# Symmetric pair sums at three quarters of the elements, two units per instruction, and a new order of the queues

**Trace summary.** How to read it: one execution, slowest core, us unless ns; L and a number is a source line. 1 busy time by engine, 2 the same in 40 slices (tenths; PEclk the granted TensorE clock), 3 DMA queues, 4 the chain that set the end, 5 groups by cost and what they waited for, 6 DMA issues and landing times.

```text
span 56.0 us, 1017 instructions
## 1 busy us (share of the span) xinstructions
PE 50.3 (90%) x336; PEld 28.7 (51%) x336; DVE 44.0 (79%) x79; ACT 34.6 (62%) x73; POOL 39.4 (70%) x30
## 2 busy tenths in 40 slices
PE   4999559999999999999999999999999999899500
PEld 2338359888873835616623233236643743599400
DVE  0020798999899879999998997999997886999800
ACT  0190713949841969769989975999977994140000
POOL 1000092775999999999999999999999999600000
PEclk9999999999999999999999999999999999999999
DMA  0568999600000000000000000000000310000592
GB/s 0 146 117 293 328 387 375 233 10 0 0 0 0 6 0 12 0 0 0 0 0 0 6 0 0 0 12 0 0 0 0 124 63 0 0 0 0 186 313 63
DMA packets 3684, 3.74 MB, mean 67 GB/s; under 512 B 352, under 2 KB 2912, under 8 KB 3680
## 3 DMA queue, kind: packets, MB, share of 16 engines
q1 hardware_dynamic: 3104, 3.23, 17.5%
q10 hardware_dynamic: 576, 0.46, 2.7%
HBM read 2.64 MB, written 1.05 MB: 66 GB/s over the span
## 4 chain that ended last, share of the span: by engine, by line
POOL 43%; PE 19%; DVE 12%; DMA 8%; POOLq 6%; issue 4%; SPq 1%; DVEq 0%
POOL pairs L281 36%; PE z_ps L691 13%; DMA x_sb<-xT_in 8%; POOLq L58 6%; POOL low L273 5%; DVE pair_sum L528 4%; PE lin_ps L731 3%; DVE y L576 2%; PE z_ps L756 2%; POOL uT L261 2%; DVE y L584 2%; DVE sum_ps L455 1%; POOL x2T L268 1%; DVE x L569 1%; PE z_ps L686 1%
## 5 line engine op out<-in xcount | busy, mean ns | idle before, releaser
L281 POOL TENSOR_TENSOR pairs<-aT 128x1024 f32<-128x1024 f32 x16 | 30.1, 1910 | 1.0 <-ACT aT L345 1.0
L357 ACT ACTIVATE h<-z_ps 128x512 f32<-128x512 f32 x41 | 21.7, 611 | 4.7 <-PE z_ps L763 2.5
L528 DVE TENSOR_REDUCE pair_sum<-pairs 128x32 f32<-128x1024 f32 x16 | 18.9, 1211 | 0.9 <-POOL pairs L281 0.9
L778 PE MATMUL sum_ps<-h,gather_sb 128*32 128x512 f32 x96 | 12.4, 602 | 0.0
L255 POOL TENSOR_TENSOR xq<-x_sb,qe 128x256 f32<-128x256 f32 (+1 forms) x5 | 3.9, 791 | 7.9 <-ACT qe L327 7.9
L691 PE MATMUL z_ps<-zT,wl_sb 128*128 128x256 f32 x24 | 5.7, 382 | 1.2 <-DVE zT L482 1.2
L759 PEld LDWEIGHTS z_ps<-high,pick_r 32*128 32x128 f32 x44 | 2.4, 181 | 7.8 <-ACT h L357 5.7
L678 PE MATMUL z_ps<-const-bfloat16-1.0 128*128 128x512 bf16 (+1 forms) x20 | 5.3, 440 | 0.8 <-PEq L927 0.8
L759 PE MATMUL z_ps<-high,pick_r 32*128 32x512 f32 x44 | 5.9, 495 | 0.0
L731 PE MATMUL lin_ps<-wl_sb,uT 128*128 128x256 f32 x24 | 5.9, 388 | 0.0
L691 PEld LDWEIGHTS z_ps<-zT,wl_sb 128*128 128x128 f32 x24 | 4.4, 190 | 2.0 <-issue 1.5
(11 more groups left out here) (57 smaller groups left out, 56.0 us busy)
## 6 DMA issues: line engine op xcount, KB each, us to landing
outT<-y SPq DMA_DIRECT2D x3, 256.0 KB, 2.3
wl_sb<-w_lin_in SPq DMA_DIRECT2D x2, 256.0 KB, 5.5
x_sb<-xT_in SPq DMA_DIRECT2D x2, 256.0 KB, 5.9
x_sb<-xT_in ACTq DMA_DIRECT2D x2, 128.0 KB, 5.3
x_sb<-xT_in SPq DMA_DIRECT2D x2, 128.0 KB, 5.1
pick_sb<-pick_in SPq DMA_DIRECT2D x1, 256.0 KB, 5.8
outT<-y SPq DMA_DIRECT2D x2, 128.0 KB, 2.4
wl_sb<-w_lin_in SPq DMA_DIRECT2D x1, 128.0 KB, 4.8
```

What stands on the lines that cost most here:

```text
L281: nc.gpsimd.tensor_tensor(pairs[:, n % SLOTS, :, :], rows.unsqueeze(2).to_broadcast([P, N, N]), rows.unsqueeze(1).to_broadcast([P, N, N]), ...
L357: nc.scalar.activation(h[:, k % RING * STRIPS + s, :], z_at(k, s)[:, :], ACT.Relu).then_inc(s_h_act, 1)
L528: nc.vector.tensor_reduce(pair_sum[:, n * N:(n + 1) * N], pairs[:, n % SLOTS, :, :], mybir.AxisListType.X, ALU.add, apply_absolute_value=T ...
L778: mm = nc.tensor.matmul(sum_ps[s * N:(s + 1) * N, :], gather_sb[:, c, :], h[:, k % RING * STRIPS + s, :], start=(c == 0), stop=(c == CHUNK ...
```

**Old kernel.**

| what | value |
| --- | --- |
| time, median of 3 runs | 57.71 us (57.61 to 57.77) |
| profiled execution, its own time | 58.04 us |
| its span | 56.0 us |
| PE busy | 50.3 us (90%) |
| DVE busy | 44.0 us (79%) |
| POOL busy | 39.4 us (70%) |
| ACT busy | 34.6 us (62%) |
| chain that ended last, share of POOL | 43% |
| granted clock of TensorE | full, in all 40 slices |

**Computes.**

```python
# layer 0
q_emb = relu(q @ W3 + b3)
x = x + relu(((32 * x + x.sum(axis=1, keepdims=True)) * q_emb[:, None, :]) @ W2 + b2)
# layer 1
qe = relu(q @ W3 + b3)
pairs = (x[:, :, None, :] + x[:, None, :, :]) * qe[:, None, None, :]
h = relu(einsum('nijd,de->nije', pairs, W1) + b1)
x = x + relu(h.sum(axis=2) @ W2 + b2)
```

**Patch.** POOL now writes, for two units at a time (a "twin"), the rows 0..31 against columns 16..31 (`pair_upper`, 1024 elements for both units) and rows 0..15 against columns 0..15 (`pair_lower`, 512 elements for both): 768 elements for each unit in place of 1024. VectorE gets the sums of items 16..31 by adding down the columns of the first block, and those of items 0..15 by adding along the rows of two blocks. The buffer holds 5 twins, where it held 8 units. The fixed orders of POOL, ACT, DVE and PE are new as well.

```diff
-SLOTS = 8
+SLOTS = 5
+HALF = N // 2
+BLOCKS = N + HALF
+TWINS = UNITS // 2
-ON_VECTOR = [(), (), (1,), (), (3,), (3,), (1, 2), (0,), (), (), (1,), ()]
+ON_VECTOR = [(), (0,), (), (1, 3), (1,), (), (0, 3), (0,), (), (), (), ()]
-        pairs = sb("pairs", [P, SLOTS, N, N])
+        pairs = sb("pairs", [P, SLOTS, 2, BLOCKS, HALF])
...
-            def pair(n):
-                rows = aT[:, n * N:(n + 1) * N]
-                pool.wait_ge(s_aT, n // GB + 1)
-                if n >= SLOTS:
-                    pool.wait_ge(s_pair_sum, n - SLOTS + 1)
-                nc.gpsimd.tensor_tensor(pairs[:, n % SLOTS, :, :],
-                                        rows.unsqueeze(2).to_broadcast([P, N, N]),
-                                        rows.unsqueeze(1).to_broadcast([P, N, N]),
-                                        ALU.add).then_inc(s_pair, 1)
+            def pair_block(n, at, rows, cols):
+
+                both = aT[:, 2 * n * N:2 * (n + 1) * N].rearrange("p (u i) -> p u i", u=2)
+                shape = [P, 2, rows.stop - rows.start, HALF]
+                return nc.gpsimd.tensor_tensor(pairs[:, n % SLOTS, :, at, :],
+                                               both[:, :, rows].unsqueeze(3).to_broadcast(shape),
+                                               both[:, :, cols].unsqueeze(2).to_broadcast(shape), ALU.add)
+
+            def pair_upper(n):
...
+                pair_block(n, slice(0, N), slice(0, N), slice(HALF, N)).then_inc(s_pair, 1)
+
+            def pair_lower(n):
...
+                pair_block(n, slice(N, BLOCKS), slice(0, HALF), slice(0, HALF)).then_inc(s_pair, 1)
...
-            def add_up(n):
-                dve.wait_ge(s_pair, n + 1)
-                nc.vector.tensor_reduce(pair_sum[:, n * N:(n + 1) * N], pairs[:, n % SLOTS, :, :],
+            def sums_of(n, rows):
+                return pair_sum[:, 2 * n * N:2 * (n + 1) * N].rearrange("p (u i) -> p u i", u=2)[:, :, rows]
+
+            def add_up_upper(n):
+
+                dve.wait_ge(s_pair, 2 * n + 1)
+                nc.vector.tensor_reduce(sums_of(n, slice(HALF, N)),
+                                        pairs[:, n % SLOTS, :, 0:N, :].rearrange("p u i j -> p u j i"),
                                         mybir.AxisListType.X, ALU.add,
+                                        apply_absolute_value=True).then_inc(s_pair_sum, 1)
+
+            def add_up_lower(n):
+
+                dve.wait_ge(s_pair, 2 * n + 2)
+                two = pairs[:, n % SLOTS, :, :, :].rearrange("p u (b i) j -> p u i b j", i=HALF)[:, :, :, 0::2, :]
+                nc.vector.tensor_reduce(sums_of(n, slice(0, HALF)), two, mybir.AxisListType.XY, ALU.add,
                                         apply_absolute_value=True).then_inc(s_pair_sum, 1)
...
             summed_half(0, 0)
+            first_mixed()
+            first_gated()
             summed_half(0, 1)
-            first_mixed()
+            summed_half(1, 0)
             gated_sum(0, 1)
-            first_gated()
-            summed_half(1, 0)
             summed_half(1, 1)
+            mixed(0, 1)
             gated_sum(1, 0)
-            mixed(0, 1)
...
-            add_up(12)
-            add_up(13)
-            add_up(14)
+            add_up_lower(5)
+            add_up_upper(6)
+            add_up_lower(6)
+            add_up_upper(7)
+            add_up_lower(7)
+            own_sum()
             with_self_end(0)
             with_self_end(1)
-            add_up(15)
-            own_sum()
             layer1(2, 0)
-            layer1_end(0)
             layer1(2, 1)
             layer1(OWN, 0)
             layer1(OWN, 1)
+            layer1_end(0)
             layer1_end(1)
...
-            turns(2)
-            lin2_own(0)
+            lin2_half(2, 0)
+            lin2_half(2, 1)
             sum_pairs(10)
             sum_pairs(11)
-            lin2_half(2, 0)
+            lin2_own(0)
             turns_end(0)
-            lin2_half(2, 1)
             turns_end(1)
+            lin2_own(1)
             lin2_end(0)
-            lin2_own(1)
             lin2_end(1)
```

More of the change, by code:

```diff
@@ L265, in own_sum @@
                 at = slice(k * GR, (k + 1) * GR)
-                pool.wait_ge(s_pair_sum, (k + 1) * GB)
+                pool.wait_ge(s_pair_sum, (k + 1) * TWINS)
                 pool.wait_ge(s_a_mix, 1)
@@ L274, in low_part @@
                                         ALU.subtract).then_inc(s_low[g], 1)
-            def pair(n):
-                rows = aT[:, n * N:(n + 1) * N]
-                pool.wait_ge(s_aT, n // GB + 1)
-                if n >= SLOTS:
-                    pool.wait_ge(s_pair_sum, n - SLOTS + 1)
-                nc.gpsimd.tensor_tensor(pairs[:, n % SLOTS, :, :],
-                                        rows.unsqueeze(2).to_broadcast([P, N, N]),
-                                        rows.unsqueeze(1).to_broadcast([P, N, N]),
-                                        ALU.add).then_inc(s_pair, 1)
+            def pair_block(n, at, rows, cols):
[5 more added lines that the diff above has]
+            def pair_upper(n):
+                pool.wait_ge(s_aT, 2 * n // GB + 1)
+                if n >= SLOTS:
+                    pool.wait_ge(s_pair_sum, 2 * (n - SLOTS + 1))
+                pair_block(n, slice(0, N), slice(0, N), slice(HALF, N)).then_inc(s_pair, 1)
+            def pair_lower(n):
+                pool.wait_ge(s_aT, 2 * n // GB + 1)
+                if n >= SLOTS:
+                    pool.wait_ge(s_pair_sum, 2 * (n - SLOTS + 1))
+                pair_block(n, slice(N, BLOCKS), slice(0, HALF), slice(0, HALF)).then_inc(s_pair, 1)
             gated(0, 1)
@@ L288, in _ @@
             gated(1, 1)
+            gated(2)
+            pair_upper(0)
             gated(3)
-            gated(2)
-            pair(0)
-            pair(1)
+            pair_lower(0)
             low_part(1)
-            pair(2)
-            pair(3)
+            pair_upper(1)
+            pair_lower(1)
+            pair_upper(2)
             gated1(3)
-            pair(4)
-            pair(5)
+            pair_lower(2)
             low_part(2)
-            pair(6)
+            pair_upper(3)
+            pair_lower(3)
             low_part(3)
[L302 to L307, removed]
-            own_sum(0)
-            pair(13)
-            pair(14)
-            pair(15)
+            pair_upper(4)
+            pair_lower(4)
+            own_sum(0)
+            pair_upper(5)
+            pair_lower(5)
+            pair_upper(6)
+            pair_lower(6)
+            pair_upper(7)
+            pair_lower(7)
         @block.scalar
@@ L375, in _ @@
             first()
+            gates(0)
+            shifted(1, 0)
             shifted(0, 0)
-            gates(0)
+            shifted(1, 1)
+            gates(1)
             shifted(0, 1)
-            gates(1)
-            shifted(1, 0)
+            own_rows(0)
+            own_rows(1)
+            shifted(3, 0)
+            shifted(3, 1)
             shifted1(0, 0)
-            shifted(1, 1)
-            shifted(3, 0)
             shifted(2, 0)
-            own_rows(0)
-            shifted1(1, 0)
             pick_parts()
             shifted(2, 1)
-            own_rows(1)
-            shifted(3, 1)
             high_part(1)
@@ L395, in _ @@
             cut(0, 3)
-            cut(1, 0)
             cut(1, 1)
             cut(1, 2)
-            shifted1(3, 0)
             cut(1, 3)
-            shifted1(2, 0)
             cut(2, 0)
+            cut(2, 1)
             cut(2, 2)
@@ L405, in _ @@
             high_part(2)
+            shifted1(1, 0)
             cut(3, 0)
-            shifted1(2, 1)
-            cut(3, 1)
             cut(3, 2)
-            cut(3, 3)
-            high_part(3)
+            shifted1(1, 1)
             cut(4, 0)
-            cut(4, 1)
             cut(4, 2)
+            cut(4, 3)
             cut(5, 0)
@@ L417, in _ @@
             cut(5, 2)
-            cut(6, 0)
-            cut(6, 3)
+            cut(5, 3)
+            shifted1(3, 0)
+            high_part(3)
+            cut(6, 1)
+            cut(6, 2)
+            shifted1(0, 1)
             cut(7, 1)
@@ L427, in _ @@
             cut(8, 3)
+            shifted1(3, 1)
             cut(9, 0)
@@ L430, in _ @@
             cut(9, 2)
-            shifted1(0, 1)
-            shifted1(1, 1)
+            shifted1(2, 0)
             cut(9, 3)
             cut(10, 0)
+            cut(10, 1)
+            turned(2)
             cut(10, 2)
@@ L440, in _ @@
             cut(11, 3)
-            turned(2)
-            shifted1(3, 1)
+            shifted1(2, 1)
             turned_end(0)
@@ L546, in own_sum @@
             def own_sum():
-                dve.wait_ge(s_pair_sum, UNITS)
+                dve.wait_ge(s_pair_sum, 2 * TWINS)
                 dve.wait_ge(s_x2T[OWN], 1)
@@ L623, in _ @@
             summed(3)
+            own_total()
+            gated_sum(3)
             rows(1)
-            gated_sum(3)
-            own_total()
             mixed(3)
             layer0(2, 0)
```

(60 more changed lines are left out.)

**After the run.** Run time went up by 4.5%.

The changed kernel takes 60.2 us (median of 4 runs, 59.93 to 60.46) against 57.67 us before; the ratio is 1.045, with an interval of 1.040 to 1.050. It is 2.5 us slower. The spans of the profiled executions are 58.7 and 56.0 us.

What follows compares the result with a forecast made beforehand. The prediction took the kernel as bound by PE's fixed queue, with POOL and DVE just keeping up. Gains of 0.3 + 0.1 + 0.1 + 0.2 = 0.7 us led to a forecast of 57.0 us, range 56.2 to 57.8.

Steps and rivals of the forecast that it cites:

- DVE still reads 16 times 1024 elements; I take 1.21 us each and no gain.: DVE's pair reductions: same count and elements as before, 1.21 us each, so no time gained on DVE.
- the strongest way to the other side: Strided column sums or two-block sums cost DVE 15% more (2.9 us), PE waits, about 58.4 us; chance of slower 0.16.
- two-block sums over two axes: DVE's sums over two axes, named beside column sums as possibly costing DVE 15% more.
- POOL's time: POOL's pair sums: 8 of 1024 elements and 8 of 512 take 23.0 us against 30.1, 7 us less.
- Bound by PE's fixed queue, with POOL and DVE just keeping up beside it.: Whole kernel: PE is busy in practically every slice from the seventh to the last linear layers, its work not reduced.
- a better filled tail: Wait of 0.8 us before `with_self_end` goes; PE had filled most of it, so 0.3 us gained.
- an earlier store: At the end, the own group's store leaves before the last parts, 0.1 us gained.
- an earlier start: First gated half no longer waits for the second of two sums, 0.38 us, perhaps 0.1 of it to PE.
- the good parts: Gains reaching the end: 0.3 tail, 0.1 store, 0.1 start, 0.2 short stalls, together 0.7 us.
- short stalls of PE: Between pair matmuls, PE's stalls for relus or POOL's low parts shrink, giving perhaps 0.2 us.
- The late sums at the end: `with_self_end` started 0.8 us after the last `sum_pairs`, behind a late pair reduction; with pairs ready early that wait goes.

**Why the prediction missed.**

The forecast was 57.0 us (56.2 to 57.8) and faster at 0.68; the kernel takes 60.2 us, 2.5 us slower than before (57.67).

**The main cause** is the access pattern of half of VectorE's pair reductions. To halve the symmetric work, the change sums items 16..31 down columns, with 64 bytes from element to element; such a reduction of 1024 float32 takes 1.90 us, one along rows 1.21 us. That is 5.6 us more on an engine that had only 2.8 us idle in the 35 us in which the pair sums are made. Work that TensorE waits for stands behind these reductions in VectorE's fixed queue, and TensorE's waits went from 0.2 to 2.6 us. With nothing changed but that the eight reductions read as many elements along memory (which leaves out the column sums), the changed kernel took 56.45 us: the step costs 3.75 us. With nothing changed in the old kernel but that eight of its sixteen reductions read down columns (128 bytes from element to element), it took 61.36 us against 57.58: 3.8 us again.

Point by point:

- **"DVE still reads 16 times 1024 elements; I take 1.21 us each and no gain."** This is the step that failed. Elements were counted, not how they lie. Column reads took 1.90 us with 64 bytes between elements, 1.96 us with 68, 1.99 us with 128, and 1.22 us with 8. Slower column reads were named as the strongest way to the other side, but at 15% on sixteen reductions (2.9 us of DVE time, 58.4 us); it was 58% on eight (5.6 us). The two-block sums over two axes, named beside them, took 1.21 us and cost nothing. The Trainium skill, page "Advanced Engine Details and Errata", section "SBUF Cachelines", says that SBUF has lines of 16 bytes and that at least two hits on a line are needed to hide the memory's latency. By that rule steps of 64, 68 and 128 bytes, one element to a line, should all pay and a step of 8 bytes should not, and the four runs agree; what is not shown is where between 8 and 64 bytes the price begins.
- **POOL's time: 23.0 us forecast, 23.3 us measured.** The forecast took half the time for half the elements. The half tables took 1.05 us rather than 0.96 us, so the time isn't quite proportional. Right but for that.
- **"Bound by PE's fixed queue, with POOL and DVE just keeping up beside it."** Right for the kernel before: with POOL's smaller tables and all reductions reading along memory, but the old queues, it took 57.16 us, so 6.8 us less on POOL gave 0.4 us. It stopped being so in the changed kernel, where DVE no longer kept up: 0.5 us idle in 37.5 us, and 46% of the chain of waits. The chain of waits had given POOL 43%; that share was where the chain happened to run while PE was just as full. It wasn't what POOL's work was worth.
- **The new order stands in the sum only as small gains (a better filled tail, an earlier store, an earlier start), and these depend on the short tables.** The new queues with the old pair work took 63.04 us, 5.5 us slower than before. PE waited 2.2 us for an operand that POOL makes between its tables (the low part of group 2), and 2.3 us for the last sums of group 3, which now stand behind all pair reductions on VectorE; POOL's last table came 2.7 us later than in the old order, after an idle wait of 2.1 us for ScalarE. Behind its last wait TensorE ran mostly at its lower clock, and that stretch took a further 1.7 us. With the smaller tables and reads along memory the same queues gave 56.45 us, 0.7 us better than the old queues with the same two. So the two parts can't be added: POOL's part is worth 0.4 us in the old order and 6.6 us in the new one.
- **The sum of 0.7 us for the good parts** (0.3 for the tail, 0.1 for the store, 0.1 at the start, 0.2 for short stalls of PE) is near to the 1.1 us that the change gives once all reductions read along memory (56.45 against 57.58), but that is in part luck, as its terms were mis-sized. The store of group 0 ahead of the last parts gave 0.6 us from the last y to the end (2.5 us with the new order in the changed kernel, with reads along memory and with the old pair work; 3.1 us in the three kernels with the old order), where 0.1 us was forecast. With reads along memory the first pair matmul of group 1 started at 16.34 us instead of 16.88, but at 16.84 in the changed kernel itself, so the gain at the start is between nothing and 0.5 us and can't be told from how early the inputs landed. With reads along memory the last matmuls came 0.8 us earlier in all. The tail's 0.3 us are about right: the smaller tables in the old order, where PE shows no wait at all from 14 us on, gave 0.4 us. The 0.2 us for short stalls are borne out by no view: from 14 to 49 us PE stood idle for 0.18 us in the kernel before, and that is the wait in the tail.
- **The late sums at the end**, a wait of 0.8 us on a late pair reduction that was to go: with the smaller tables in the old order it went, as forecast. In the changed kernel they start 1.2 us after PE has finished the sums over pairs that they need, behind slow reductions that now all stand ahead of them.

**What to carry to other kernels.**

Before halving symmetric work, look at how the consumer will read the half: a column sum in float32 with 64 bytes or more between elements cost 1.6 times a row sum of as many elements, and here the saving went to POOL, where 6.8 us less gave 0.4 us in the old order, while the bill went to VectorE, which had 2.8 us left. Price a reduction by its pattern, and compare what it adds with the idle time of its own engine in that stretch. Added time less idle time gave 3.8 us where 3.75 us were measured, and in the old kernel 3.4 where 3.8 were: an estimate good to about half a microsecond. When a change moves work and reorders queues at once, cost the order for the work it will really have; the order that goes with the short POOL tables lost 5.5 us with the long ones.

**What the runs showed of the hardware.**

- VectorE, reduction of 128 x 1024 float32 from SBUF to 32 sums: 1.21 us at a step of 4 bytes, 1.22 at 8, 1.90 at 64, 1.96 at 68, 1.99 at 128 (the last worked out from a mean). A row pitch of 17 elements in place of 16 is no cure.
- The reduction over two axes (rows of 16 in two blocks) took 1.21 us, as a single row of 32: the extra axis cost nothing here, with inner runs of 16 elements side by side.
- POOL, sum of two broadcast operands: 1.87 us for 1024 elements from start to start, 1.91 us by itself, 1.05 us for 512.
- With the new queues and the old pair work, TensorE stood 2.2 us without a matmul near the end. After it the granted clock went down to a mean of 0.61 for the last 3.4 us, and the same twelve matmuls took 3.30 us in place of 1.92: the stretch behind a wait of 2.3 us was 1.7 us longer as well. A wait as long at 26 us in the same run left the clock at full, so the wait alone is not shown to be the cause.
- A reduction down columns took 1.87 us when POOL had finished all its work and 1.92 us at most beside it: POOL's work is not what makes it slow.
